# Linear attention's sums made beside the input norm, type weights made once, expert weights loaded earlier

### What does this kernel compute?

```python
xn = _layernorm(x)
# three layers: typed Q, K, V (4 node types), keys times W_E (3 edge types), softmax over
# each node's edges, sum of V, then Wo, layer norm, GELU network, layer norm
x = x + gnn(xn) + mix(xn)
x = x + ffn(_layernorm(x))          # 8 experts, three 256x256 products each

def mix(seq):                       # 4 heads of 64
    q, k, v = heads(seq @ wq.T), heads(seq @ wk.T), heads(seq @ wv.T)
    k, v = _layer_norm(k, ln_k_g, ln_k_b), _layer_norm(v, ln_v_g, ln_v_b)
    kv = einsum('bhsd,bhse->bhde', k, v) / S
    return merge(einsum('bhsd,bhde->bhse', q, kv)) @ wo.T + bo
```

### What was edited?

`x` is asked for in the first stage of the head, into a part of the arena that the head does not use. `build_first_norm` takes the place of `build_input_norm` and of the linear attention's loop: each block of 128 normalised rows is also transposed, projected and summed there, 49 steps written out. The weights' columns are centred by head beforehand, so the projected keys and values have no mean by head; the norm's gains and shifts are applied to the sums afterwards, and a column of ones in the right operand gives the sums of keys and values. `build_mixed`, a new stage, makes `mixed` and the type weights of all three layers, and stores the latter; `build_rows` loads its layer's. The experts' weights (three tensors of 2 MB) are loaded in every layer's tail.

```diff
...
+def rows_at_top(k):
...
+    return k.arena[:, ROWS_AT:ROWS_AT + NP // P * D].rearrange("p (b d) -> p b d", d=D)
...
+def build_visits(nc, k, x, src, dst, edge_type, node_type, dram):
...
                 sp.dma_start(types_i, node_type.rearrange("(b p) -> p b", p=P)).then_inc(s["types"], 16)
+            sp.dma_start(rows_at_top(k), x.rearrange("(b p) d -> p b d", p=P)).then_inc(k.rows_in, 16)
             sp.wait_ge(s["comb_made"], 1)
...
-def build_input_norm(nc, k, x, dram):
...
+def build_first_norm(nc, k, w, dram):
...
+    rows = rows_at_top(k)
...
         @block.sync
         def _(sp):
-            sp.dma_start(rows, x.rearrange("(b p) d -> p b d", p=P)).then_inc(s["loaded"], 16)
+            for to, n in ((wk, "wk"), (wv, "wv"), (wo, "wo")):
+                sp.dma_start(to, w[n].rearrange("(f p) n -> p f n", p=P)).then_inc(s["wk_in"], 16)
+            for c in range(NCH):
+                sp.wait_ge(s["ln_unit"], c + 1)
+                sp.dma_start(chunk_rows(dram.xn, c), unit[c % 2]).then_inc(s_stored[c % 2], 16)
+                sp.dma_start(chunk_rows(dram.state, c), unit[c % 2]).then_inc(s_stored[c % 2], 16)
...
+            def root_of(n):
+                b = n % 2
+                pool.wait_ge(s["spread"], n + 1)
+                if n >= 2:
+                    pool.wait_ge(s["scaled"], n - 1)
+                pool.tensor_tensor(root[b], spread_of[b], eps_sum, ALU.add).then_inc(s["root_eps"], 1)
+                pool.wait_ge(s["root_eps"], n + 1)
+                pool.tensor_tensor(root[b], root[b], minus_half, ALU.pow).then_inc(s["root"], 1)
+            for t in range(-6, BLK):
+                if (t + 6) % 4 == 0 and (t + 6) // 4 < NCH:
+                    c = (t + 6) // 4
+                    inverse_root(pool, s, "ln", c + 1, moments[c % 2], rstd[c % 2], eps[:, 0:NB], minus_half[:, 0:NB])
+                if 0 <= t + 1 < BLK:
+                    root_of(t + 1)
...
+            def turn(n):
+                pe.wait_ge(s["ln_unit"], n // NB + 1)
+                if n >= 2:
+                    pe.wait_ge(s["xcopied"], n - 1)
+                for f in range(2):
+                    t = pe.transpose(k.psum[:, T_BANK + n % 2, f * P:(f + 1) * P],
+                                     unit[n // NB % 2][:, n % NB, f * P:(f + 1) * P], k.ident[:, :])
+                t.then_inc(s["xturned"], 1)
+            def project(n):
+                pe.wait_ge(s["xcopied"], n + 1)
+                if n == 0:
+                    pe.wait_ge(s["w_centred"], 1)
+                if n >= 4:
+                    pe.wait_ge(s["scaled"], n - 3)
+                for f in range(2):
+                    t = pe.matmul(k.psum[:, KV_BANK + n % 4, :], xT[n % 2][:, f, :], m.wkvT[:, f, :],
+                                  start=(f == 0), stop=(f == 1))
+                t.then_inc(s["projected"], 1)
+            def gather(n):
+                pe.wait_ge(s["scaled"], n + 1)
+                of = kv[n % 2]
+                for f in range(2):
+                    pe.matmul(k.psum[:, S_BANK, f * (P + 1):(f + 1) * (P + 1)], of[:, f, 0:P], of[:, f, P:2 * P + 1],
+                              start=False, stop=True, skip_group_check=True)
+                    t = pe.matmul(k.psum[:, S_BANK, 2 * P + 2 + f:2 * P + 3 + f], of[:, f, P:2 * P], of[:, f, 2 * P:2 * P + 1],
+                                  start=False, stop=True, skip_group_check=True)
+                t.then_inc(s["product"], 1)
+            for t in range(-3, BLK):
+                if 0 <= t + 3 < BLK:
+                    turn(t + 3)
+                if 0 <= t + 2 < BLK:
+                    project(t + 2)
+                if t >= 0:
+                    if t == 0:
+                        pe.wait_ge(s["ones"], 2)
+                    gather(t)
...
+            def copy(n):
+                act.wait_ge(s["xturned"], n + 1)
+                if n >= 2:
+                    act.wait_ge(s["projected"], n - 1)
+                act.copy(xT[n % 2].rearrange("p f n -> p (f n)"), k.psum[:, T_BANK + n % 2, 0:2 * P]).then_inc(s["xcopied"], 1)
+            def squares(n):
+                act.wait_ge(s["projected"], n + 1)
+                act.wait_ge(s["spread"], n)
+                act.activation(square, k.psum[:, KV_BANK + n % 4, :], ACT.Square).then_inc(s["squared"], 1)
+            for t in range(-3, BLK):
+                if 0 <= t + 3 < BLK:
+                    copy(t + 3)
+                if 0 <= t + 2 < BLK:
+                    squares(t + 2)
         @block.vector
...
+            def measure(c):
+                norm_moments(dve, s, "ln", c + 1, rows[:, c * NB:(c + 1) * NB, :], stats[c % 2], moments[c % 2])
+            def normalise(c):
+                if c >= 2:
+                    dve.wait_ge(s_stored[c % 2], 32 * (c // 2))
+                    dve.wait_ge(s["xturned"], min(NB * (c - 1), BLK))
+                norm_rows(dve, s, "ln", c + 1, rows[:, c * NB:(c + 1) * NB, :], unit[c % 2], moments[c % 2], rstd[c % 2])
+            def centre_weights():
+                dve.wait_ge(s["copied"], 2)
+                by = m.wkvT.rearrange("p f (g d) -> p f g d", d=MD)
+                dve.tensor_reduce(sums, by, AX, ALU.add).then_inc(s["w_sums"], 1)
+                dve.wait_ge(s["w_sums"], 1)
+                dve.tensor_scalar(sums, sums, 1.0 / MD, None, ALU.mult).then_inc(s["w_mean"], 1)
+                dve.wait_ge(s["w_mean"], 1)
+                dve.tensor_tensor(by, by, along(sums, 3, MD), ALU.subtract).then_inc(s["w_centred"], 1)
+            def spread_by_head(n):
+                dve.wait_ge(s["squared"], n + 1)
+                if n >= 2:
+                    dve.wait_ge(s["root_eps"], n - 1)
+                dve.tensor_reduce(spread_of[n % 2], square.rearrange("p (g d) -> p g d", d=MD), AX, ALU.add
+                                  ).then_inc(s["spread"], 1)
+            def scale(n):
+                dve.wait_ge(s["root"], n + 1)
+                if n >= 2:
+                    dve.wait_ge(s["product"], n - 1)
+                dve.tensor_tensor(kv[n % 2][:, :, 0:D].rearrange("p f (g d) -> p f g d", d=MD),
+                                  k.psum[:, KV_BANK + n % 4, :].rearrange("p (f g d) -> p f g d", f=2, d=MD),
+                                  along(root[n % 2].rearrange("p (f g) -> p f g", f=2), 3, MD),
+                                  ALU.mult).then_inc(s["scaled"], 1)
+            dve.wait_ge(k.rows_in, 16)
+            for t in range(-6, BLK):
+                if t == -4:
+                    centre_weights()
+                if (t + 6) % 4 == 0 and (t + 6) // 4 < NCH:
+                    measure((t + 6) // 4)
+                if (t + 5) % 4 == 0 and 0 <= (t + 5) // 4 < NCH:
+                    normalise((t + 5) // 4)
+                if 0 <= t + 1 < BLK:
+                    spread_by_head(t + 1)
+                if t >= 0:
+                    scale(t)
...
+def build_mixed(nc, k, w, gnn, dram):
...
+        s_loaded = [s["loaded0"], s["loaded1"], s["loaded2"]]
+        @block.sync
+        def _(sp):
+            for to, n in zip(g, ("ln_v_g", "ln_v_b")):
+                sp.dma_start(to, w[n].partition_broadcast(P)).then_inc(s["in"], 16)
+            with nc.allow_non_contiguous_dma(reason="once, 64 words"):
+                for to, n in zip(col, ("ln_k_g", "ln_k_b", "ln_v_g", "ln_v_b")):
+                    for half in range(2):
+                        sp.dma_start(to[half * MD:(half + 1) * MD], w[n].unsqueeze(1)).then_inc(s["in"], 16)
+            sp.dma_start(wq, w["wq"].rearrange("(f p) n -> p f n", p=P)).then_inc(s["in"], 16)
+            for layer in range(L):
+                for t in range(TN):
+                    part = slice(t * HD, (t + 1) * HD)
+                    for of, to in ((gnn["W_Q"], wts[layer][part, :, 0:HD]), (gnn["W_V"], wts[layer][part, :, HD:2 * HD])):
+                        sp.dma_start(to, of[layer:layer + 1, t].rearrange("a h d e -> (a d) h e")).then_inc(s_loaded[layer], 16)
+            for layer in range(L):
+                sp.wait_ge(s["weights"], layer + 1)
+                sp.dma_start(dram.weights[layer], wts[layer].rearrange("p h n -> p (h n)")).then_inc(s["stored"], 16)
+            sp.wait_ge(s["stored"], 16 * L)
...
-def build_type_weights(nc, k, w, layer, weights):
...
+            for f in range(2):
+                t = pe.matmul(k.psum[:, f, 0:D], paired[:, f, :], wq[:, f, :], start=True, stop=True)
+            t.then_inc(s["first"], 1)
...
+            for o in range(2):
+                for f in range(2):
+                    t = pe.matmul(k.psum[:, 2 + o, 0:D], first[:, f, o * P:(o + 1) * P], m.woT[:, f, :],
+                                  start=(f == 0), stop=(f == 1))
+            t.then_inc(s["second"], 1)
+            for layer in range(L):
+                pe.wait_ge(s_loaded[layer], 16 * (3 * TN + TE + 1))
+                pe.wait_ge(s["weights"], layer)
+                if layer == 0:
+                    pe.wait_ge(s["copied"], 2)
+                for h in range(H):
```

(241 more changed lines are left out.)

181 lines of the change are left out of this document (removed).

### What did one profiled run look like?

One profiled execution on the slowest core, in us unless ns is written; L12 is line 12 of the kernel. 1 busy time (PEld: TensorE's weight loads), 2 busy tenths in 40 slices (PEclk: granted clock), 3 DMA queues, 4 the chain that ended last, 5 costly groups with the idle time before them and its releaser, 6 DMA issues. The chain is left out here.

```text
span 6956.8 us, 97496 instructions
## 1 busy us (share of the span) xinstructions
PE 6153.6 (88%) x25396; PEld 4152.1 (60%) x25396; DVE 4753.8 (68%) x9039; ACT 3511.8 (50%) x8136; POOL 2697.9 (39%) x3027
## 2 busy tenths in 40 slices
PE   0979999989978999998997899999899666999999
PEld 0956666656675666665667666666566434666666
DVE  4579999955557999996555699999755682333223
ACT  0567777742246777774224577777522111222222
POOL 1177777710016777772001577777300130000000
PEclk9999999989989999998998999999899888999999
DMA  5787777720068777773005877777400201000000
GB/s 149 253 252 235 236 235 235 235 64 30 27 211 263 235 235 236 234 236 95 30 33 172 272 235 234 236 235 235 122 30 30 70 23 25 21 24 24 24 24 18
DMA packets 603206, 1010.79 MB, mean 145 GB/s; under 512 B 113687, under 2 KB 436723, under 8 KB 602835
## 3 DMA queue, kind: packets, MB, share of 16 engines
q0 software_dynamic: 207120, 674.60, 32.1%
q1 hardware_dynamic: 379107, 318.02, 15.0%
q10 hardware_dynamic: 16608, 13.97, 0.6%
HBM read 847.70 MB, written 158.62 MB: 145 GB/s over the span
## 5 line engine op out<-in xcount | busy, mean ns | idle before, releaser
L736 POOL DMA_INDIRECT arena<-scratch_rows,idx_key x2496 | 2364.6, 947 | 902.8 <-issue 665.5
L823 PE MATMUL psum<-table,arena 128*128 x4992 | 1317.9, 388 | 78.8 <-ACT arena L753 62.5
L823 PEld LDWEIGHTS psum<-table,arena 128*128 128x128 f32 x4992 | 948.1, 193 | 233.8 <-issue 84.8
L839 PE MATMUL psum<-arena 128*128 128x264 f32 x2496 | 820.9, 411 | 185.0 <-issue 153.2
L381 POOL TENSOR_TENSOR arena<-arena 128x4 f32<-128x4 f32 x117 | 24.0, 205 | 2358.2 <-DVE arena L353 2358.2
L843 PE MATMUL psum<-arena 128*128 128x264 f32 x2496 | 904.4, 444 | 0.0
L773 ACT COPY table<-psum 128x264 f32 x1248 | 464.1, 372 | 716.5 <-PE psum L843 716.0
L910 DVE TENSOR_TENSOR arena<-psum,arena 128x1024 f32<-128x1024 f32 x624 | 751.5, 1204 | 77.4 <-DMA arena<-scratch_rows,idx_key 54.1
L760 ACT ACTIVATE arena<-iota_row,keycol 128x128 bf16<-128x128 f32 x2496 | 796.5, 392 | 0.0
L925 DVE TENSOR_TENSOR arena<-psum,arena 128x1024 f32<-128x1024 f32 x624 | 754.2, 1209 | 2.8 <-ACT psum L778 2.8
L916 DVE TENSOR_REDUCE arena<-arena 128x32 f32<-128x1024 f32 x624 | 751.2, 1204 | 0.4
(11 more groups left out here) (209 smaller groups left out, 8254.7 us busy)
## 6 DMA issues: line engine op xcount, KB each, us to landing
scratch_rows<-arena SPq DMA_DIRECT2D x294, 384.0 KB, 3.0
arena<-scratch_keyrow SPq DMA_DIRECT2D x624, 128.0 KB, 4.4
arena<-scratch_rows,idx_key POOLq DMA_INDIRECT x2496, 4.2
arena<-scratch_state SPq DMA_DIRECT2D x52, 512.0 KB, 3.7
scratch_state<-arena SPq DMA_DIRECT2D x39, 512.0 KB, 2.9
arena<-scratch_state POOLq DMA_DIRECT2D x147, 128.0 KB, 3.2
arena<-scratch_masks SPq DMA_DIRECT2D x156, 96.0 KB
arena<-in_x SPq DMA_DIRECT2D x1, 6656.0 KB, 21.7
```

The source lines that it names most:

```text
L736: pool.indirect_dma_start(out=slots(n)[:, q, 0:KV], out_offset=None, in_=dram.rows, in_offset=bass.IndirectOffsetOnAxis(ap=k.idx_key[:, m: ...
L823: t = pe.matmul(k.psum[:, 2 * (n % 2) + q // 2, (q % 2) * D:(q % 2 + 1) * D], pick_t[n % 2][:, q, :], k.queries[:, ds(blocks[q], 1), :].re ...
L839: pe.matmul(k.psum[:, A_BANK + pair, 0:RW], pick[n % 2][:, 2 * pair, :], rows[:, 0], start=True, stop=True)
```

### What were the times without the change?

| what | before |
|---|---|
| time, median of 3 runs | 6962.28 us (6962.26 to 6965.38) |
| the profiled execution's own time | 6958.78 us |
| its span | 6956.8 us |
| TensorE (PE) / VectorE (DVE) / ScalarE (ACT) / GpSimd (POOL) busy | 88% / 68% / 50% / 39% |
| mean granted TensorE clock | 0.962 of full speed |
| stretch 5500 to 5600 us (in the linear attention's loop) | PE 72.01, DVE 88.48, ACT 20.04, POOL 36.78 us busy, clock 0.85 |
| stretch 5300 to 5350 us (in the third layer's tail) | PE 47.80 us busy of 50, DMA share 0.08 |
| first and last of the loop's 49 sums by head (L1478) | start at 5483.5 and 5730.6 us |

### What was expected?

Stages meet at barriers, so every stage's whole length counts. Removals of 361 us less additions of 10 + 158 + 57 + 5 = 230 us gave 131 us less, 6831 us; it predicted 6830 us, between 6785 and 6880.

### What happened to the run time?

Change in run time: -2.6%.

The kernel takes 6780.16 us (median of 4 runs, 6778.76 to 6783.4) where the kernel before took 6963.83 in the same comparison: a ratio of 0.9738, 95% interval 0.9725 to 0.9751. The profiled execution took 6781.22 us; its span is 6779.6, 177.2 us under the span before.

A forecast was written before the change was run, and what follows sets the result against it.

The forecast's parts named there:

- 288 us for the linear attention: Linear attention stage, from 5463.7 to 5752.1 us: its whole length was to go, 288 us.
- 22 for the load of x: Between the load's issue and the first statistics: 22 us were to go as it moves under the edge lists.
- a block two steps ahead, with centred weights: New norm stage: VectorE some 2.4 us a block, GpSimd 2.3, ScalarE 1.0; TensorE the limit at an estimated 3.7.
- a serial chain: Old linear attention loop: its block took 5.1 us because its norm ran serially through VectorE, GpSimd and TensorE.
- what the prediction gave TensorE for a block: New norm stage: projection 1.98 us at full clock plus another 1.7, together 3.7; 181 us for 49 blocks.
- the small products' 1.7 us: New norm stage, each block on TensorE: transposes, sums and four one-column products, another 1.7 us beside the projection.
- Moving it under the edge lists: Head: the load of x, 6.6 MB, goes ahead of that stage's own stores, estimated to wait 10 us.
- 27 were booked: New norm stage: about 27 us for weights, the first chunk and the end, beside the blocks' 181.
- 57 were: New small stage: many loads, two folded products and three serial layers of weights, estimated at 57 us.
- 5 were booked: Layers' tails: the 6 MB loaded there cost perhaps 5 us in all, by delaying the second state chunk.
- 51 were booked: Three stages of type weights were to go, each the 17 us seen in the first layer: 51 us.
- The feared case: Norm stage: tiny products and waits keep TensorE's clock lower; 6.7 us a block adds 147, 6978 us; chance of slower 0.03.

### Why was the prediction right in direction and short in size?

**The main cause.** The kernel became 183.7 us faster (6963.83 to 6780.16) because a stage of 288.4 us, which ran 49 blocks at 5.1 us each, is gone, and the same 49 blocks cost 2.79 us each inside the norm stage, which grew by only 83.9 us. The block needs two things to be that cheap. First, VectorE has far less to do in it. The loop before was held mostly by VectorE, the third busy figure of this row of the trace before: 215.38 us of 247.10, or 4.49 us in each of 48 blocks.

```profile
5483.50:5730.60 247.10, 176.10 (x479) 77.56 (x478) 215.38 (x475) 48.01 (x96) 86.45 (x95) 0.83 0.11 34
```

In the new stage it is 2.04 us a block (80.40 us of 110), the norm of x included, since means, gains and shifts are no longer worked out in the block. Second, the block's chain (square, sum by head, root, scale) runs on ScalarE, VectorE and GpSimd while TensorE works on the next two blocks, and TensorE, busy for 110.0 us of 110, keeps its full clock.

Take either away and the gain shrinks or goes. With one step of the look-ahead taken away, and not one operation added, the kernel took 6958.38 us: TensorE then waited 1.97 us in every block and its granted clock in the stage fell to 0.75. With gain and shift alone put back on VectorE, VectorE became the limit and the stage took 53.0 us more. The look-ahead by itself is not new: the loop before also projected two blocks ahead. The whole of the old VectorE work was not put back. An estimate from these rows: its 4.49 us and the norm's own 0.67 (2.04 less 0.69 and 0.68 for the new block's sum and scale) make some 5.2 us a block, so that by this estimate the look-ahead alone would leave the stage about 116 us longer.

**Right: what is removed.** The prediction booked 288 us for the linear attention and 22 for the load of x; the trace after shows the first gone, 288.4, and the first statistics at the very start of the norm stage. It also said that a block two steps ahead, with centred weights, would leave VectorE 2.4 us and make TensorE the limit. VectorE had 2.04, TensorE no gap in 110 us, and taking TensorE's one-column products away shortened the stage, though by 6.9 us only, as the chain through the other engines stands close behind. For the old block's 5.1 us it named a serial chain; VectorE's own 4.49 us are most of it.

**Wrong: TensorE's time for a block.** The step that failed is what the prediction gave TensorE for a block: 1.98 us for the projection and another 1.7 for transposes, sums and one-column products, together 3.7. The trace has 1.71 and 1.08, together 2.79, so both terms were too large, and the small products' by more (0.62 us against 0.27). The 1.98 is the length of a row of the old loop, where the four matmuls stood between waits. In the new stage the same row is 1.88 us long, but the next product starts 1.71 after it. The third layer's tail before already showed that pace: ten matmuls of the same 512 columns in 4.46 us, 0.45 each and so 1.78 for four.

```profile
5419.55 4.46 PE L1278 MATMUL psum<-arena,tail 128*128 128x512 f32 x10
```

For the small products' 1.7 us the prediction names no row; back to back they took 0.26 for the transposes and 0.82 for the sums and the one-column products. Over 49 blocks the two terms are 0.91 x 49 = 45 us, about the whole distance to the result in the span: 131 us less forecast, 177.2 measured. The Trainium skill, "TensorE: Matmul & The Clock Gate", section "Step-by-step: what each phase is for", says that a single matmul pays for its drain while a stream of them costs about its columns each; the direction agrees with 1.98 against 1.71 us here.

**Wrong, and hidden by the rest: the load of x.** Moving it under the edge lists was to cost 10 us; it cost 19.3 (16 in three other profiles with the load in that place). The prediction saw that it goes ahead of the stage's stores, but not that a small load of the next stage also queues in line: SyncE's issue of the first store took 14.62 us behind it, and the reach of the tiles was asked for at 37.12 us instead of 18.64. With the load put behind that one the norm stage started at 98.80 us and the kernel took 6754.87 us. The Trainium skill, "DMA: Bandwidth & Descriptors", section "Queues, rings and completion order", says that each DMA engine takes the descriptors of a queue's ring in order; the two traces agree, 37.12 against 18.44 us for the same small load.

**Smaller terms, which nearly cancel.** The start and end of the norm stage took 19 us (155.6 less 49 x 2.79) where 27 were booked; the new small stage 50.8 where 57 were; the second state chunk of a tail was not late enough to matter, where 5 were booked. The type weights gave back 54 us where 51 were booked: 17.0 in the first layer, and the ways from a tail to the next layer's rows shortened by 18.4 and 18.5. Against this, the three stretches of rows and edges together grew by 11.4, nearly all in the second layer (1283.8 to 1293.7 us). What lengthened that one was not tried; the four experiments' profiles had 1291.6 to 1292.5 us there.

**The feared case exists, but waits bring it on.** The prediction's way to the other side was four tiny products and many waits a block that keep TensorE at the lower clock, with 6.7 us a block and 6978 us. The change has the tiny products and hardly a wait, and its clock was 1.00. With the look-ahead one step shorter, the same products and a 2.0 us wait in every block, the clock was 0.75, a block took some 6.5 us and the kernel 6958.38 us: near the feared price. That this is also the time of the kernel before is chance.

### What carries over to other kernels?

Price an engine that will be saturated by its pace in a stretch where it already is saturated (start to start), not by the length of a row that stands between waits. Where a block's chain runs through several engines, do two counts: the work of the busiest one of them (VectorE's 4.49 us a block before, 2.04 after), and how many blocks are ahead of the chain, as one step too few cost 182 us here, part by the wait and part by TensorE's clock. Put a large early load behind the small transfers of its queue that something waits for: here that took 18 to 22 us off the head.

### What did the runs show of the hardware that was not expected?

The clock nearly doubled the price of a wait. With one step less of look-ahead the wait itself was 1.97 us a block; the same projections' busy time rose from 94.7 to 156.1 us besides, at a mean granted clock of 0.75 instead of 1.00, so the stage lost 182 us where the wait alone would be 97. In the block looked at the clock was 1.00 in the sums and transposes right behind the wait and 0.52 in the projection after them.

The issue of a DMA is not always short: it took 0.33 us for the first store of the edge lists without x ahead of it, and 14.62 us for the same store behind the 6656 KB of x. The issue of x itself took 6.51 us there, right behind four loads issued within 2 us, and 0.40 us when it came 13 us later, behind one small load. What makes an issue long was not tried.
